# Two moved steps in a chain of attention layers: a shift row copied by ScalarE, and pair weights scaled before the rows of a projection

### Which function is being tuned?

```python
# x: (32, 128, 256), ctx: (32, 128, 256); the four stages follow each other
x = x + xattn0(layernorm(x), ctx)     # 512 rows x 16 heads of 16: softmax(q k^T / 4) v
x = x + experts(layernorm(x))         # router, 2 of 8 experts of 256x512, and one shared
x = x + xattn1(layernorm(x), ctx)     # see below
x = x + butterfly_ffn(layernorm(x))   # 256 -> 1024 -> butterflies -> gelu -> 256

def xattn1(c, q):
    s = (c*w_cq) @ q^T + c@w_c + q@w_q + biases
    a = softmax(s, over q);  u = a @ q                # "pair weights" and attended rows
    b = softmax(max over q of s, over c);  g = b @ c   # one row for each tile
    return concat(c, u, c*u, c*g) @ W_l^T + b_l
```

### What was edited?

In the first attention DVE's copy of the shift of half 1 is gone. ACT's function takes the half as an argument and is called twice: for half 0 where it was, and for half 1 behind the exponents of half 0 and ahead of qs. Waits and increments on semaphores keep their meaning. In the third attention the four wz rows leave `q2c` and become a function `q2_rows`, which DVE calls behind `weights`. Nothing else changes. No instruction is added or dropped in total.

```diff
-                    def shift(t):                      # DVE
-                        if 0 <= t < NB:
-                            dve.wait_ge(s_tm, 2 * t + 2)
-                            if t >= 1:
-                                dve.wait_ge(s_st1, 2 * t)
-                            V.tensor_copy(mT[:, 1, :], TM).then_inc(s_em[1], 1)
...
-                        shift(t + 1)
...
-                    def shift(t):                      # ACT
-                        if 0 <= t < NB:
-                            act.wait_ge(s_tm, 2 * t + 1)
+                    def shift(t, h):
+                        if 0 <= t < NB:
+                            act.wait_ge(s_tm, 2 * t + h + 1)
                             if t >= 1:
-                                act.wait_ge(s_st1, 2 * t - 1)
-                            A.copy(mT[:, 0, :], TM).then_inc(s_em[0], 1)
+                                act.wait_ge(s_st1, 2 * t - 1 + h)
+                            A.copy(mT[:, h, :], TM).then_inc(s_em[h], 1)
...
-                        shift(t + 1)
+                        shift(t + 1, 0)
...
                         exponents(t + 1, 0)
+                        shift(t + 1, 1)
                         query_high(t + 3)
...
                                br5[:, p % 2, :].unsqueeze(1).broadcast_to([P, C, 2]), ALU.mult).then_inc(s_qn, 1)
+
+                    def q2_rows(p):
+                        if 0 <= p < NP:
                             dve.wait_ge(s_qn, p + 1)
...
                         q2c(i - 1)
                         weights(i)
+                        q2_rows(i - 1)
                         centred(i + 1)
```

### What did one profiled run look like?

The page is one execution under the profiler, slowest core; times in us unless marked ns, Lnnn a source line. Parts: engine busy times, 40 slices in busy tenths (PEclk is TensorE's granted clock), DMA queues, the critical chain, the costliest instruction groups (busy, mean ns, idle before and its releaser), DMA issues. The chain is left out here.

```text
span 1123.5 us, 27288 instructions
## 1 busy us (share of the span) xinstructions
PE 1001.6 (89%) x9398; PEld 770.3 (69%) x9398; DVE 745.6 (66%) x1732; ACT 547.1 (49%) x1091; POOL 568.2 (51%) x743
## 2 busy tenths in 40 slices
PE   5898888677699899999999999949998995999998
PEld 3666666455488756666666666627787884898987
DVE  6999999756376634444544445558999974666663
ACT  5888888632255433333332222334443434766764
POOL 6776767205354479999991293047656501000000
PEclk9999999978699999999999999979999998999999
DMA  4454444347599684554221111323443312111110
GB/s 140 149 160 150 143 152 130 98 143 223 184 310 323 216 247 154 170 174 160 86 62 48 48 53 53 99 80 104 127 131 114 109 38 66 39 58 38 56 48 29
DMA packets 113819, 137.96 MB, mean 123 GB/s; under 512 B 12352, under 2 KB 102432, under 8 KB 111904
## 3 DMA queue, kind: packets, MB, share of 16 engines
q1 hardware_dynamic: 104464, 101.63, 29.0%
q0 software_dynamic: 9232, 34.67, 9.3%
HBM read 83.96 MB, written 52.30 MB: 121 GB/s over the span
## 5 line engine op out<-in xcount | busy, mean ns | idle before, releaser
L1121 ACT CAST hT<-HT 128x512 f16<-128x512 f32 x71 | 41.7, 587 | 184.5 <-PE HT L1063 184.5
L943 POOL DMA_INDIRECT xs_d<-ht,slot x64 | 67.2, 1050 | 85.8 <-DMA ht<-h_d 39.3
L1070 PE MATMUL Ye<-wm,hT 128*128 x852 | 105.1, 273 | 1.7 <-DVE hT L1155 1.5
L1070 PE MATMUL Ge<-wm,xT 128*128 x426 | 104.8, 383 | 1.0 <-DVE xT L1159 1.0
L1070 PE MATMUL Ue<-wm,xT 128*128 x426 | 103.7, 379 | 0.0
L1070 PEld LDWEIGHTS Ye<-wm,hT 128*128 128x128 f16 x852 | 83.0, 98 | 25.8 <-issue 3.1
L1866 ACT ACTIVATE gf<-H,bup,wdesc 128x256 f32<-128x256 f32 x128 | 72.1, 565 | 50.0 <-DVE g L1835 32.8
L1894 PE MATMUL H<-T6s,wm 128*128 128x256 f16 x768 | 95.5, 275 | 0.9 <-DVE T6s L1830 0.9
L1906 PE MATMUL Y<-wm,g 128*128 128x256 f16 x768 | 93.8, 273 | 1.6 <-DVE g L1835 1.6
L1835 DVE SCALAR_TENSOR_TENSOR g<-gf,g 128x512 f16<-128x512 f32 x64 | 44.5, 695 | 67.8 <-ACT g L1871 67.7
L1360 POOL DMA_INDIRECT yg<-ys_d,slot x64 | 64.6, 1009 | 39.1 <-POOLq L1009 21.8
(11 more groups left out here) (273 smaller groups left out, 2523.3 us busy)
## 6 DMA issues: line engine op xcount, KB each, us to landing
stage<-in_L_ffn_W_dram SPq DMA_DIRECT2D x24, 512.0 KB
xs_d<-zeros SPq DMA_DIRECT2D x36, 256.0 KB, 2.6
ys_d<-ye SPq DMA_DIRECT2D x71, 128.0 KB, 1.7
xe<-xs_d SPq DMA_DIRECT2D x69, 128.0 KB, 2.3
bw<-in_L_ffn_up_weights_dram POOLq DMA_DIRECT2D x7, 1024.0 KB, 6.6
bw<-_L_ffn_down_weights_dram POOLq DMA_DIRECT2D x7, 1024.0 KB, 5.3
xb<-in_x_dram SPq DMA_DIRECT2D x32, 128.0 KB, 2.4
cb<-in_ctx_dram SPq DMA_DIRECT2D x32, 128.0 KB, 2.3
```

The lines of the kernel that those rows point to most:

```text
L943: nc.gpsimd.indirect_dma_start(out=xs_d[:, :], out_offset=bass.IndirectOffsetOnAxis(ap=slot[:, j, 2 * t + i:2 * t + i + 1], axis=0), in_=h ...
L1070: last = nc.tensor.matmul(bank, left[:, xp, c, :], wm[:, kind, bass.ds(e, 1), wp, c * width:(c + 1) * width], start=i == 0 and c == 0, sto ...
```

### How fast was the old version?

| What | us |
|---|---|
| median of the runs (3) | 1129.15 |
| lowest, highest of these runs | 1126.81, 1134.13 |
| the profiled execution: its own time | 1125.32 |
| its span, first to last instruction | 1123.5 |
| first attention, all of it | about 230 |
| third attention, its steady part | 770 to 930 of the span |

### What was predicted before the run?

First attention was taken as bound by a four-engine ring through the DVE/POOL block, then by ACT's ring. Savings of 7.0 + 1.5 = 8.5 us gave 1120.6 us against the median, range 1112.5 to 1127.5.

### Did it help?

Run time went down by 1.0%.

| What | before | after |
|---|---|---|
| median of 6 runs each, us | 1128.53 | 1117.9 |
| lowest, highest, us | 1126.81, 1134.13 | 1115.23, 1119.51 |
| the profiled execution: its own time, its span, us | 1125.32, 1123.5 | 1116.16, 1114.6 |

The ratio of after to before on record is 0.9896, 95% interval 0.9872 to 0.9920: 1.04% faster. (The quotient of the two medians alone is 0.9906.) The forecast of 1120.6 lies 0.24% above the median, and the range of 1112.5 to 1127.5 holds it. The sum was made against the profiled execution: it should have lost 8.5 us of its span and lost 8.9. The two terms of that sum did not both come true, though.

A forecast was written before the change was run, and what follows sets the result against it.

The forecast's parts named there:

- The block turns round: First attention: DVE's x starts 0.26 us ahead of POOL's qs and runs unblocked in 0.42 us.
- The point from which it decides: First attention, x against POOL's qs: POOL goes first if x's lead is below 0.09 us.
- The new period: First attention, mT to mT on ACT: 6.07 us instead of 6.32, set by ACT's ring, saving 0.25 us.
- rival 2: First attention: the scores set the period; 12.6 + 1.5 us saved, 1115 us; chance 0.15.
- rival 3: The copy costs ACT 0.27 us and the third attention gives nothing; 4.2 us saved, 1125 us; chance 0.18.
- The sum of 7.0 for the stage: First attention: 28 periods at 0.25 us saved each, 7.0 us.
- Rival 1: First attention: POOL's qs stays ahead of x, period 6.49 us; 1132.5 us, slower than before; chance 0.08.
- What is left is one gap: Third attention: only the wait between q2n and wz gets covered, 0.11 us for each of 14 pairs, 1.5 us.
- The upper bound: Third attention: at most 0.26 us a pair, 3.6 us, if the rest of m behind xbl (0.15) goes too.
- Rival 5: Third attention: PE's 1.01 us before A goes for some 15 pairs, 15 us more; 1105.5 us; chance 0.04.
- Rival 4: Third attention: m gets in ahead of xbl, 0.15 us for each of 14 pairs, 2.1 us more; 1118.5 us; chance 0.05.
- buys nothing: Third attention: DVE's 0.37 us wait for the scores at nm is worth nothing, since m is held until xbl ends.

The follow-up runs named there:

- the run with the shift ahead on PE: Changed kernel with PE's shift matmul of half 0 ahead of the values of half 1: 1121.2 us, ratio 0.9963 to before.
- the long filler: Changed kernel plus an unneeded two-input multiply on DVE where the copy of the shift stood: 1126.07 us, ratio 1.0003 to before.
- the second copy of ACT: Changed kernel in which ACT copies the second shift twice, once to an unread tile: 1120.97 us, ratio 0.9952 to before.
- The version with c first: Changed kernel with the four wz rows behind c (order pa, c, rows): 1107.7 us, ratio 0.983; repeated, 1108.21 us, 0.9853 to before.

### Why the prediction held, step by step

**The block turns round.** Right, down to the lead: 0.26 forecast, 0.256 measured. The point from which it decides was put at 0.09. The runs put it lower for this pair. x won with a lead of 0.03 (the first tile of the run with the shift ahead on PE) and lost when it came 0.03 behind (the first tile of the long filler). By the Trainium skill, "SBUF — State Buffer", section "SBUF: two separate sides", whichever starts first gets the pair of ports for the whole instruction; at these leads of x the traces agree. m over xbl stays the exception, and a larger one than the 0.02 of the earlier trace rows: in 11 pairs of before m starts 0.02 to 0.06 ahead of xbl and takes 1.43 to 1.47. No single lead that decides for every pair of instructions comes out of the traces.

**The new period.** 6.07 forecast, 6.07 measured, and the second copy of ACT shows that it is ACT's ring that sets it, so rival 2 (the scores) falls. The copy costs ACT 0.15 to 0.18 (85.48 to 85.63, and 6.25 less 6.07), not 0.27: rival 3 falls too. The sum of 7.0 for the stage came out as 6.55 in the trace and as 6.0 (3.9 to 8.0) in the run with this edit alone.

**Rival 1**, POOL ahead of x at a period of 6.49, did not happen. The long filler brought it about by hand, at 6.48. Its price was right, its point was put too high.

**The third attention** is the term that was mis-sized: 1.5 us forecast, 4.9 in the trace and 4.2 with the edit alone. The step at fault is "What is left is one gap". It took the 0.87 of c for c's own time, though 0.15 of it was a wait behind a gather, which moving c by 0.13 undoes. c's row has nothing that marks it as waiting, since a blocked instruction counts as busy; its fastest executions, 0.41 a half at 772 and 901 us of before, would have told. The upper bound, 0.26 a pair or 3.6 us, is what the edit gives, but by luck: its second piece was the rest of m behind xbl, which did not go (m still ends 0.16 behind xbl, 836.30 and 836.14), and c's 0.15 was of the same size. The 4.9 of the trace also has the 0.08 a pair of vT, which is not the edit's. With it nm to nm fell by 0.34, more than the 0.3 from which the prediction called itself wrong. Rival 5 (PE's wait before A really goes) falls, since the wait moved to Tc. Rival 4 (m ahead of xbl) did not happen in the changed kernel.

**The wait at nm.** That DVE's wait there for the scores "buys nothing" was wrong as a statement on this stage, though the change did not remove that wait. The version with c first did, and gained 0.47 for each pair.

**The total.** 8.5 forecast, 8.9 in the profiled execution, 10.6 between the medians. The terms by stage are 11.5 in the trace, and 2.6 came back in stages without an edit. That 8.5 and 8.9 lie so close is therefore luck: a term that was 3.4 too small stood against that 2.6. Executions of a program that is the same up to there differ by 2.4 us in the first of these stages, so a single profile cannot tell whether the change has a part in it; that stays open.

### What carries over to other kernels?

Where two engines exclude one another, a moved instruction is worth what it does to the order at the block, not its own length: 0.13 us of added work cost next to nothing here and 0.40 cost all the gain. Compare an instruction's time in its place with its fastest execution elsewhere before calling it work, since waiting at such a block counts as busy. A wait that stands ahead of a block is not free: take it away, and work slips in before the block closes.

### What was not expected of the hardware?

- A gather that POOL issues (0.95 us) held the first half of DVE's c where c started 0.50 to 0.52 into it: it took 0.55 instead of 0.40. A start 0.38 or 0.47 into it cost nothing. A late start alone is not enough, though: in the changed kernel the second halves of c, right behind first halves that were not held, start 0.70 to 0.78 into the gather and take 0.40. The 64 wz rows of before, with two inputs, took 0.47 to 0.49, and 48 of them ran beside gathers. The Trainium skill, "SBUF — State Buffer", section "Who interferes with whom", has an instruction of VectorE with two inputs from SBUF contend only with one of GpSimd that reads SBUF, and one in a two-port mode with any. That would fit the wz rows and the held c; what the gather holds, and when, and which mode c ran in, no run here shows.
- The filler with two inputs took 0.48 beside POOL's ks, where a product of the same size takes 0.28 and the filler itself, with no ks beside it, 0.26 to 0.28; the copy from PSUM in its place before took 0.27 beside the same ks.
